# A graph layer and a top-2 expert layer on one core: sums of the last stage shared out anew between TensorE, VectorE and GpSimd, and two zero fills moved to VectorE

**Trace summary.** The page is one execution under the profiler, slowest core; times in us unless marked ns, Lnnn a source line. Parts: engine busy times, 40 slices in busy tenths (PEclk is TensorE's granted clock), DMA queues, the critical chain, the costliest instruction groups (busy, mean ns, idle before and its releaser), DMA issues.

```text
span 537.9 us, 14574 instructions
## 1 busy us (share of the span) xinstructions
PE 481.9 (90%) x5169; PEld 419.1 (78%) x5169; DVE 418.7 (78%) x1047; ACT 384.5 (71%) x961; POOL 298.0 (55%) x463
## 2 busy tenths in 40 slices
PE   1799989999999999999935899999999999999990
PEld 0455559898888988989824899998999999897880
DVE  4889677888989989989767678887777777764676
ACT  1455648888888988977653688888888888888210
POOL 5683003564545546445302577778777777662473
PEclk9999989999999999999966899999999999999996
DMA  9410022444453454421130233333333333224984
GB/s 218 105 35 1 1 80 85 149 130 132 133 153 111 129 142 127 114 79 41 38 108 22 62 98 105 110 118 109 120 103 104 102 92 114 66 59 114 236 232 137
DMA packets 45345, 56.69 MB, mean 105 GB/s; under 512 B 5614, under 2 KB 38118, under 8 KB 45273
## 3 DMA queue, kind: packets, MB, share of 16 engines
q1 hardware_dynamic: 37732, 39.35, 26.2%
q0 software_dynamic: 6464, 15.46, 9.8%
q10 hardware_dynamic: 1077, 0.94, 0.8%
HBM read 39.73 MB, written 17.99 MB: 107 GB/s over the span
## 4 chain that ended last, share of the span: by engine, by line
PE 63%; DVE 12%; ACT 9%; DMA 7%; issue 5%; POOL 3%; SPq 0%; ACTq 0%; DVEq 0%; POOLq 0%
PE PS L1326 14%; PE PS L1314 14%; PE PS L1206 7%; PE PS L1207 7%; PE PS L1125 4%; PE PS L1157 4%; DMA xh_tab<-arena 3%; DMA arena<-xh_tab,tok_of 3%; PE PS L1302 2%; ACT W L985 2%; PE PS L1365 2%; DVE W L1473 2%; ACT AGG L898 2%; PE PS L1374 1%; PE PS L1375 1%
## 5 line engine op out<-in xcount | busy, mean ns | idle before, releaser
L1206 PE MATMUL PS<-arena,AGG 125*128 125x257 f16 (+1 forms) x625 | 147.8, 274 | 0.0
L1207 PE MATMUL PS<-arena,AGG 125*128 125x256 f16 x625 | 147.2, 273 | 0.0
L898 ACT ACTIVATE AGG<-PS 125x500 f16<-125x500 f32 (+1 forms) x175 | 92.9, 547 | 29.4 <-PE PS L1157 27.0
L1314 PE MATMUL PS<-arena,AGG 128*128 128x128 f16 x1536 | 97.7, 221 | 1.2 <-issue 0.8
L1326 PE MATMUL PS<-AGG,arena 128*128 128x256 f16 x768 | 95.8, 273 | 1.3 <-DVE AGG L1811 1.1
L793 POOL DMA_INDIRECT arena<-xh_tab,tok_of x64 | 74.0, 1156 | 35.9 <-DVE tok_of L1747 14.9
L1314 PEld LDWEIGHTS PS<-arena,AGG 128*128 128x128 f16 x1536 | 89.9, 99 | 1.9 <-issue 1.3
L799 POOL DMA_INDIRECT z_tab<-arena,meta_of x64 | 72.7, 1135 | 28.7 <-issue 18.2
L1473 DVE TENSOR_TENSOR W<-table,arena 128x1024 f16<-128x1024 f16 x119 | 81.5, 704 | 3.2 <-PE PS L1157 3.1
L1326 PEld LDWEIGHTS PS<-AGG,arena 128*128 128x128 f16 x768 | 72.7, 98 | 10.1 <-DVE AGG L1811 1.2
L1041 ACT ACTIVATE arena<-PS,arena 128x128 f32<-128x128 f32 x256 | 73.2, 368 | 9.2 <-PE PS L1314 1.5
(11 more groups left out here) (262 smaller groups left out, 852.9 us busy)
## 6 DMA issues: line engine op xcount, KB each, us to landing
W<-in_L_ffn_w SPq DMA_DIRECT2D x60, 256.0 KB, 3.1
W<-z_tab SPq DMA_DIRECT2D x5, 896.0 KB
out<-AGG SPq DMA_DIRECT2D x25, 125.0 KB
xh_tab<-arena SPq DMA_DIRECT2D x25, 125.0 KB
out<-W SPq DMA_DIRECT2D x5, 448.0 KB
W<-in_x SPq DMA_DIRECT2D x2, 784.0 KB
AGG<-out SPq DMA_DIRECT2D x6, 224.0 KB
arena<-xh_tab,tok_of POOLq DMA_INDIRECT x64
```

What stands on the lines that cost most here:

```text
L898: a.activation(AT[j % 2][0:BT, :, QT * GD * s:QT * GD * s + n * GD].rearrange("p h (g l) -> p h g l", l=GD), (p_A0[s % 2] if j == 0 else p ...
L1206: t.matmul(p_agg[j % 2], AT[j % 2][0:rows, h, :], HW[0:rows, h, D:HS - 1], start=(h == 0), stop=False)
L1207: ins = t.matmul(p_agg[j % 2][:, 0:D], AT[j % 2][0:BT, h, :], HW[0:BT, h, 0:D], start=False, stop=(h == NB - 1))
L1314: ins = t.matmul(p_h[s % 2][:, c * P:(c + 1) * P], w1e[:, s % 2, wa, k, c * P:(c + 1) * P], xT[:, s % 2, xa, k, :], start=(y == 0), stop=( ...
```

**Starting point.**

| | us |
|---|---|
| median of three timed runs | 543.09 |
| lowest and highest of them | 540.54, 543.5 |
| the profiled execution's own time | 539.72 |
| its span, from first to last instruction | 537.9 |
| busy in the span: TensorE, VectorE, ScalarE, GpSimd | 481.9, 418.7, 384.5, 298.0 |
| waits of VectorE's statistics for TensorE's line 1375 after 489 | 12.4, seven times |
| waits of SyncE's stores for GpSimd's line 866 in the tail | 12.9, three times |
| mean DMA rate over the span | 105 GB/s |

**Reference program.**

```python
x = x + gnn(layernorm(x))            # feat @ W_self + mean over incoming edges(feat[src]) @ W_neigh + b
y = layernorm(x)
logits = y @ gate_w + gate_b
vals, idx = top_k(logits, 2);  w = softmax(vals)
h = relu(einsum(y, w1) + b1);  expert_out = einsum(h, w2) + b2
moe = sum(w * expert_out[idx])
z = y + moe
x = x + (z - mean(z)) / sqrt(var(z) + 1e-5) * gamma + beta
```

**Change tried.** Four things change in the tail, and one in the expert stage.

- In the first three chunks (`FOLDED`) TensorE leaves out the product with the identity, ten in all; VectorE adds the first expert's rows to the sum instead, one instruction for a piece of two blocks, and writes the result over those rows in `Z`. Statistics and centring of these chunks read it there instead of in PSUM.
- TensorE does six pieces' residual ahead of the first sums (`FIRST_PIECES`) instead of eight; the seventh and eighth follow the first chunk's sums.
- The last chunk of three blocks becomes one of two and one of a single block, so there are eight chunks.
- GpSimd adds four chunks' residual (`POOLED`) instead of three, so VectorE's `finish` begins with the fifth.
- The two zero fills go from GpSimd's place behind the sixth gather to VectorE, behind its copies for item 1.

```diff
-TAIL = [2, 4, 4, 4, 4, 4, 3]
-POOLED = 3
+TAIL = [2, 4, 4, 4, 4, 4, 2, 1]
+POOLED = 4
+FOLDED = 3
+FIRST_PIECES = 6
...
             for n in range(FETCH_AHEAD):
                 fetch(n)
-            g.memset(b2f, 0.0).then_inc(b2_zeroed, 1)
-            g.memset(G3, 0.0).then_inc(g3_zeroed, 1)
...
                 for b in range(lo, hi):
-                    t.matmul(p_sum[i % 8][:, b - lo, :], ident[0:BT, 0:BT], Z[0:BT, b, 0, :], start=False, stop=False)
+                    if CHUNK_OF[i] >= FOLDED:
+                        t.matmul(p_sum[i % 8][:, b - lo, :], ident[0:BT, 0:BT], Z[0:BT, b, 0, :], start=False, stop=False)
                     ins = t.matmul(p_sum[i % 8][:, b - lo, :], diag_r[:, b, :], Z[0:BT, b, 1, :], start=False, stop=(b == hi - 1))
                 ins.then_inc(p_made, 1)
 
-            for i in range(AHEAD):
+            for i in range(FIRST_PIECES):
                 residual(i)
-            ahead = AHEAD
+            ahead = FIRST_PIECES
             for q in range(NT):
                 for i in range(len(PIECES)):
                     if CHUNK_OF[i] == q:
                         expert_sums(i)
-                while q >= 1 and ahead < len(PIECES) and CHUNK_OF[ahead - 8] <= q - 1:
+                while ahead < len(PIECES) and (ahead < 8 or (q >= 1 and CHUNK_OF[ahead - 8] <= q - 1)):
                     residual(ahead)
                     ahead += 1
...
             for n in range(NITEM + 3):
                 run_item(load_w, n - 3, 3, None)
+                if n == 1:
+                    dve.wait_ge(xt_lo, NB)
+                    dve.wait_ge(xx_stored, (NB + 1) * DMA)
+                    dve.wait_ge(xh_stored, (NB + 1) * DMA)
+                    v.memset(b2f, 0.0).then_inc(b2_zeroed, 1)
+                    v.memset(G3, 0.0).then_inc(g3_zeroed, 1)
                 if n == 2:
                     split(0, 0)
...
                         dve.wait_ge(p_made, i + 1)
+                        if q < FOLDED:
+                            link(v.tensor_tensor(Z[0:BT, lo:hi, 0, :], p_sum[i % 8][:, 0:hi - lo, :], Z[0:BT, lo:hi, 0, :], ALU.add))
                         for b in range(lo, hi):
-                            sums.append(p_sum[i % 8][:, b - lo, :])
+                            sums.append(Z[0:BT, b, 0, :] if q < FOLDED else p_sum[i % 8][:, b - lo, :])
                             ins = v.bn_stats(stats3[0:BT, b - b0, :], sums[-1])
```

More of the change, by code:

```diff
@@ L1352, in _ @@
             CHUNK_OF = [max(q for q in range(NT) if TAIL_AT[q] <= lo) for lo, hi in PIECES]
-            AHEAD = 8
             def residual(i):
```

**Effect.** New time over old: 0.9947, so faster.

The changed kernel takes 537.71 us (median of seven runs, 535.1 to 538.99), the kernel before, on the same chip, 540.54 (seven runs, 539.41 to 543.5): ratio **0.9947**, 95% interval 0.9922 to 0.9973, 2.8 us less where 3.65 were forecast. Profile against profile it is 537.34 against 539.72, 2.4 us less.

What follows compares the result with a forecast made beforehand. Bounds: gapless TensorE in the expert stage; row landings, VectorE's final sums and the last store in the tail. Gains 1.05 + 1.4 + 1.2 = 3.65 us off the 543.09 median gave 539.4 us, range 536.2 to 541.8.

Steps and rivals of the forecast that it cites:

- Zero fills: Start of expert stage: fills cost VectorE 1.4 us under idle time; TensorE's next first-layer product comes 1.05 us sooner.
- from there on TensorE goes without a gap: Expert stage after item 2's first second-layer product: TensorE never waits, so time lost or gained there stays; 1.05 us booked.
- both are hidden by the whole stage: Expert stage: GpSimd's seventh gather 2.4 us sooner, SP's small bias loads some 6 us sooner, neither counting towards the time.
- GpSimd adds chunk 3: Tail: VectorE loses that chunk's final sum, 1.6 us; GpSimd's extra 2.35 us add leaves chunk 5's scales covered.
- Fewer products: Tail: ten identity products dropped free 4.3 us of TensorE, and first sums may start at 495.93 instead of 498.12.
- of 4.3 us 1.2 remain there: TensorE at chunk 5 in the tail: rows must land first, so only 1.2 us of the freed time remain.
- Three blocks become two and one: End of tail: smaller last chunks; last sum at 532.45 against 533.85, 1.4 us, and last store 1.2 us shorter.
- That the rows hold nothing up: Rival, faster: rows land two us sooner and VectorE's chain sets the tail's end; 537.9 us, chance 0.12.
- That the adds cost more than they free: Rival, no change: VectorE's adds in the tail take 1.4 us each and delay later chunks; 541.5 us, chance 0.22.
- That TensorE loses its clock: Rival, slower: TensorE's stops for rows in the tail drop its clock to 1.2 GHz; 551.5 us, chance 0.04.

Runs made afterwards that it cites:

- e3: Kernel before without the gathers of items 8 to 63, zero fills on GpSimd, output not the reference's; 1.0013 of before.
- e4: Kernel before without the gathers of items 8 to 63, zero fills on VectorE, output not the reference's; 0.9981 of before.
- e5: Changed kernel with gathers issued seven items ahead instead of six; 533.41 us, 0.9882 of before.
- e6: Changed kernel with zero fills back on GpSimd and gathers seven items ahead; 0.9914 of before.
- e9: Changed kernel with gathers seven items ahead and GpSimd adding three chunks' residual instead of four; 0.9943 of before.
- e2: Changed kernel with the zero fills moved back to GpSimd, so only the tail is changed; 0.9933 of before.
- e10: Changed kernel with gathers seven items ahead and the last three blocks as one chunk again, seven chunks; 0.9920 of before.
- e12_split: Changed kernel with gathers seven items ahead, seven chunks, and the last chunk's store cut behind its second block; 0.9884 of before.
- e8_nofold: Changed kernel with TensorE doing all 25 identity products again, no add on VectorE; 0.9969 of before.
- e1: Kernel before with only the zero fills moved to VectorE; 1.0002 of before.

**Why the prediction was right in its total and wrong in one step.**

- **Total.** 539.4 was forecast, 537.71 measured, inside 536.2 to 541.8; faster by 0.53%, just past what a measurement can tell. Part of this is luck. The forecast was taken from a median of three, 543.09, that four more runs brought down to 540.54: a base 2.55 us too high and a gain 0.8 too high partly cancel. Of the 3.65 us of gain 2.8 came, and by the profiles 0.51 of them arose ahead of the change: the tail and its store gave 2.65 of 2.6 forecast, the expert stage lost 0.78 where 1.05 were booked.
- **Zero fills: the local step held, the one behind it failed.** Price 1.33 us against 1.4, hidden as named; the lead 0.97 against 1.05. What failed is "from there on TensorE goes without a gap, … so what is lost here is never made up", and "both are hidden by the whole stage" of GpSimd's gathers. GpSimd's first scatter did move along, but its seventh gather came, against the first turn, 0.81 us sooner and not 2.4, since it then waited for ScalarE, and the gathers behind it were taken to be early enough. The chain and one product's neighbourhood were read; the waits of TensorE over the stage, which had 1.4 us for gathers in before already, were not. The rows of before thus held the answer: a stage with waits in it is not paced by TensorE alone. The lead is worth its 1.05 us as soon as the gathers have room (e3 and e4, e5 and e6).
- **GpSimd adds chunk 3:** 1.6 forecast for VectorE's relief, 1.5 measured (e9). Chunk 5's scales were covered as forecast: they ended at 526.69, VectorE asked for them at 528.14.
- **Fewer products:** of "of 4.3 us 1.2 remain there" 0.66 came: chunk 5's products began 28.59 us behind the tail's start, 29.25 in before. The mechanism was right: TensorE's stops came within 0.2 us of the forecast and the landing set the start. What was off is the landing, 28.45 us where 28.0 were taken; in e2, where it came at 28.04, the start gained 1.07.
- **Three blocks become two and one:** the shorter store was worth 1.6 and not 1.2, and the price on VectorE was inside the 1.4 without being told apart: 1.1 us were given back (e10). The last final sum's parts add up: 0.66 + 1.5 - 1.1 = 1.06, 1.04 measured and 1.4 forecast. So the good agreement of tail and store, 2.65 against 2.6, is a store underestimated by 0.4 against a last sum overestimated by nearly as much.
- **The rivals.** That the rows hold nothing up: out, TensorE waits for them 0.58, 1.21 and 0.56 us. That the adds cost more than they free: out, 0.69 us. That TensorE loses its clock: not in this kernel, where 1.21 us of stop left it at 1.00; but it happened in two others, below.

**What to carry to other kernels.**

A lead is worth what the slowest loop behind it leaves of it: before booking one, list what the engine waits for over the whole stage, not beside the edit. Where one queue issues gathers and scatters in turn, the gather's place decides whether a slow landing stops the consumer; moving it ahead of one scatter (0.9947 to 0.9882) gave about as much as all the work on the tail (0.9933). Cutting the last chunk smaller buys a shorter store and pays with another round of fixed steps; measure both ends. And where rows land by chance sooner or later, compare parts from the landing only if the profile shows that the landing sets the pace.

**What was not expected of the hardware.**

- **The clock after a stop.** In `e12_split` chunk 1's rows landed late and TensorE stood 2.63 us; its next eight products took 3.48 us instead of 1.96, with a granted clock of 0.50 (1.2 GHz) over the first 1.92 of them, in the stretch 498.28 to 500.20 above. In `e6_ahead7_tail` a stop of 2.66 us was followed by 3.04 us for the eight. TensorE's timelines of the two:

```profile
498.28 3.48 PE L1379 MATMUL PS<-W 125*125 125x256 f32 x8 [2.63 <-DMA W<-z_tab]
```

```profile
500.22 3.04 PE L1376 MATMUL PS<-W 125*125 125x256 f32 x8 [2.66 <-DMA W<-z_tab]
```

  Behind stops of 1.21 us (after) and 1.26 (e12) the eight took 1.96.
- **The same rows land at different speeds.** One and the same loads of 6.4 MB brought chunk 5 between 27.58 and 32.61 us after the tail's start. In `e6_ahead7_tail`, `e8_nofold` and `e12_split` chunk 1 came 5.5 to 5.9 us behind chunk 0 instead of 4.1 to 4.4; in e6 two of the sixteen completions of its large load came 0.8 and 1.4 us behind the others, in e12 1.1 and 1.4. Why they do is open.
- **A drain that costs more with less to drain.** With 8 gathers instead of 64 GpSimd's last instruction ran 7.15 us in both profiles, 2.1 to 2.3 with all of them (before, e1, after, e2).
